# Four fields to one TensorE instruction, with weights on a block diagonal

**Profiler page.** The page is one execution under the profiler, slowest core; times in us unless marked ns, Lnnn a source line. Parts: engine busy times, 40 slices in busy tenths (PEclk is TensorE's granted clock), DMA queues, the critical chain, the costliest instruction groups (busy, mean ns, idle before and its releaser), DMA issues.

```text
span 394.0 us, 1569 instructions
## 1 busy us (share of the span) xinstructions
PE 142.2 (36%) x600; PEld 110.4 (28%) x600; DVE 339.3 (86%) x78; ACT 30.1 (8%) x52; POOL 0.7 (0%) x6
## 2 busy tenths in 40 slices
PE   5995443535253434434352524422522300000000
PEld 3873323324242423233242423322422300000000
DVE  3999999999999999999999999898988989893000
ACT  3121010100001010101010010100000000000000
POOL 0000000000000000000000000000000000000000
DMA  8999999999999999999999999999999999999995
GB/s 289 415 429 435 435 429 442 433 424 442 422 453 437 438 413 434 456 421 456 404 450 450 398 456 440 409 450 427 433 444 427 433 450 404 450 444 409 444 439 231
DMA packets 7398, 167.41 MB, mean 425 GB/s; under 512 B 2272, under 2 KB 2272, under 8 KB 3040
## 3 DMA queue, kind: packets, MB, share of 16 engines
q1 hardware_dynamic: 7248, 167.31, 98.9%
q10 hardware_dynamic: 144, 0.02, 0.0%
HBM read 3.48 MB, written 163.84 MB: 425 GB/s over the span
## 4 chain that ended last, share of the span: by engine, by line
DVE 48%; DMA 32%; issue 10%; PE 1%; SPq 0%; DVEq 0%
DVE ring L130 48%; DMA out_dram<-ring 31%; DMA x_sb<-in_r_inputs_dram 1%; PE proj_ps L177 1%; PE xT_ps L163 1%; SPq L97 0%; DVEq L125 0%; DVEq L122 0%
## 5 line engine op out<-in xcount | busy, mean ns | idle before, releaser
L130 DVE TENSOR_TENSOR ring<-x_sb,proj_ps 128x6400 f32<-128x6400 f32 (+3 forms) x78 | 339.3, 4422 | 20.0 <-DMA out_dram<-ring 13.4
L177 PE MATMUL proj_ps<-w_sb,xT 32*128 32x32 f32 x400 | 94.6, 396 | 168.7 <-DVE ring L130 168.7
L177 PEld LDWEIGHTS proj_ps<-w_sb,xT 32*128 32x128 f32 x400 | 88.9, 323 | 191.0 <-issue 190.6
L163 PE MATMUL xT_ps<-ident,x_sb 128*32 128x128 f32 x200 | 51.7, 414 | 4.4 <-DMA x_sb<-in_r_inputs_dram 4.4
L148 ACT COPY xT<-xT_ps 32x512 f32<-32x512 f32 (+2 forms) x51 | 28.8, 566 | 270.1 <-PE xT_ps L163 270.1
L163 PEld LDWEIGHTS xT_ps<-ident,x_sb 128*32 128x32 f32 x200 | 21.5, 128 | 13.8 <-issue 4.4
L148 ACT ACT_TABLE_LOAD x1 | 1.3, 1283 | 1.2 <-PEq L204 1.2
L109 POOL TENSOR_SCALAR_AFFINE_SELECT ident<-ident 128x128 f32<-128x128 f32 x1 | 0.3, 292 | 0.2 <-POOL ident L107 0.2
L107 POOL MEMSET ident<- 128x128 f32 x1 | 0.2, 204 | 0.3 <-POOLq L204 0.3
L204 POOL MEMSET const-bfloat16-1.0<- 128x1 bf16 x1 | 0.1, 101 | 0.0
L204 POOL MEMSET const-uint8-127<- 128x1 uint8 x1 | 0.1, 101 | 0.0
## 6 DMA issues: line engine op xcount, KB each, us to landing
out_dram<-ring SPq DMA_DIRECT2D x13, 7200.0 KB, 35.6
out_dram<-ring SPq DMA_DIRECT2D x3, 4000.0 KB, 16.9
out_dram<-ring SPq DMA_DIRECT2D x2, 5600.0 KB, 20.7
out_dram<-ring SPq DMA_DIRECT2D x6, 1600.0 KB, 10.3
out_dram<-ring SPq DMA_DIRECT2D x4, 2400.0 KB, 12.3
out_dram<-ring SPq DMA_DIRECT2D x3, 3200.0 KB, 14.1
out_dram<-ring SPq DMA_DIRECT2D x1, 6400.0 KB, 23.0
out_dram<-ring SPq DMA_DIRECT2D x1, 4800.0 KB, 18.1
```

The lines of the kernel that those rows point to most:

```text
L130: nc.vector.tensor_tensor(out=ring[:, slot * ROW:(slot + fields) * ROW].rearrange("p (i j e) -> p i j e", i=fields, e=E), in0=x_sb[:, x_co ...
L163: last = nc.tensor.transpose(xT_ps[:, half + i * P:half + (i + 1) * P], x_sb[:, (a + i) * E:(a + i + 1) * E], ident[:, :])
L177: last = nc.tensor.matmul(proj_ps[:, bank + i * E:bank + (i + 1) * E], xT[:, half + i * P:half + (i + 1) * P], w_sb[:, f * E:(f + 1) * E], ...
```

**Starting point.**

| | before |
|---|---|
| time, median of 3 (lowest to highest) | 396.04 us (395.98 to 396.14) |
| the profiled execution: time, span | 396.05 us, 394.0 us |
| TensorE matmul busy | 142.2 us (36%), 600 instructions |
| TensorE weight load busy | 110.4 us (28%) |
| VectorE busy | 339.3 us (86%), 78 instructions |
| ScalarE busy | 30.1 us (8%) |
| DMA, mean rate | 425 GB/s, 167.41 MB |
| granted TensorE clock | 1.00 |

**Task.**

```python
# inputs x: (512, 50, 32), w: (50, 32, 32), float32
proj = jnp.einsum('bfe,feg->bfg', x, w)          # every field by its own 32x32 matrix
out = proj[:, :, None, :] * x[:, None, :, :]     # every pair of fields
return out.reshape(512, 50 * 50, 32)             # 163.84 MB
```

**Modification.** From lot 2 on, one transpose instruction takes the 128x128 piece of x that holds four fields, which stand below each other on the 128 partitions of the result; one copy moves it, and one matmul with 128 contracted rows and a 128x128 block of weights projects all four. Field f's 32x32 weights stand on partitions 32 x (f mod 4) onward and in columns 32 x f onward, and everything else in the weight tile is zero, so that each such block is block diagonal. VectorE and GpSimd each fill half of that tile with zeros at the start, and ScalarE's queue then issues four loads of weights, one for each group of 32 partitions; the sync queue no longer loads weights. Lots 0 and 1 go as before, from a small tile of their own. Lots end where a tile of 50 fields ends, with a lot of two there, so there are 53 lots for 51.

```diff
--- before.py
+++ after.py
@@ -4,7 +4,10 @@
 
 P = 128
 RING = 27
-LOTS = [1, 3] + [4] * 49
+GROUP = 4
+
+LOTS = [1, 3] + [4] * 11 + [2] + ([4] * 12 + [2]) * 3
+HEAD_LOTS = 2
 BANKS = 6
 IN_FLIGHT = 8
 CHUNKS = [1, 1, 1, 1, 2, 2, 2, 2, 2, 3, 3, 3, 4,
@@ -59,18 +62,22 @@
 
         ring = sb("ring", [P, RING * ROW])
         x_sb = sb("x_sb", [P, TILES * ROW])
-        w_sb = sb("w_sb", [E, ROW])
+
+        w_sb = sb("w_sb", [P, ROW])
+        w_first = sb("w_first", [E, GROUP * E])
         ident = sb("ident", [P, P])
-        xT = sb("xT", [E, 2 * 4 * P])
-
-        xT_ps = ps("xT_ps", [E, 2 * 512])
+        xT_first = sb("xT_first", [E, GROUP * P])
+        xT = sb("xT", [P, 2 * P])
+
+        xT_ps = ps("xT_ps", [P, 2 * 512])
         proj_ps = ps("proj_ps", [P, BANKS * 512])
 
         x_head_loaded = sem("x_head_loaded")
         x_tile_loaded = sem("x_tile_loaded")
         x_loaded = sem("x_loaded")
-        w_head_loaded = sem("w_head_loaded")
-        w_loaded = sem("w_loaded")
+        w_first_loaded = sem("w_first_loaded")
+        w_zero = sem("w_zero")
+        w_loaded = [sem(f"w_loaded{i}") for i in range(GROUP)]
         ident_zero = sem("ident_zero")
         ident_ready = sem("ident_ready")
         transposed = sem("transposed")
@@ -87,7 +94,6 @@
             def _(sp):
                 sp.dma_start(x_sb[:, 0:HEAD], x_rows[:, 0:HEAD]).then_inc(x_head_loaded, 16)
                 sp.dma_start(x_sb[:, HEAD:ROW], x_rows[:, HEAD:ROW]).then_inc(x_tile_loaded, 16)
-                sp.dma_start(w_fields[:, 4:F, :], w_rows[:, 4:F, :]).then_inc(w_loaded, 16)
                 sp.dma_start(x_sb[:, ROW:TILES * ROW], x_rows[:, ROW:TILES * ROW]).then_inc(x_loaded, 16)
 
                 for c, (a, b) in enumerate(chunks):
@@ -104,6 +110,7 @@
 
             @block.gpsimd
             def _(pool):
+                nc.gpsimd.memset(w_sb[:, HEAD:ROW], 0.0).then_inc(w_zero, 1)
                 nc.gpsimd.memset(ident[:, :], 0.0).then_inc(ident_zero, 1)
                 pool.wait_ge(ident_zero, 1)
                 nc.gpsimd.affine_select(out=ident[:, :], in_=ident[:, :], compare_op=ALU.not_equal, fill=1.0,
@@ -111,6 +118,7 @@
 
             @block.vector
             def _(dve):
+                nc.vector.memset(w_sb[:, 0:HEAD], 0.0).then_inc(w_zero, 1)
                 dve.wait_ge(x_head_loaded, 16)
                 dve.wait_ge(x_tile_loaded, 16)
                 freed = 0
@@ -137,15 +145,25 @@
 
             @block.scalar
             def _(act):
-                act.dma_start(w_fields[:, 0:4, :], w_rows[:, 0:4, :]).then_inc(w_head_loaded, 16)
+                act.dma_start(w_first[:, :].rearrange("e (f g) -> e f g", g=E),
+                              w_rows[:, 0:GROUP, :]).then_inc(w_first_loaded, 16)
+                act.wait_ge(w_zero, 2)
+                for i in range(GROUP):
+                    act.dma_start(w_fields[i * E:(i + 1) * E, i:F:GROUP, :],
+                                  w_rows[:, i:F:GROUP, :]).then_inc(w_loaded[i], 16)
                 for n, (a, b) in enumerate(lots):
                     half = (n % 2) * 512
-                    width = (b - a) * P
                     act.wait_ge(transposed, n + 1)
-                    if n >= 2:
+                    if n < HEAD_LOTS:
+                        nc.scalar.copy(xT_first[:, a * P:b * P],
+                                       xT_ps[0:E, half:half + (b - a) * P]).then_inc(xT_ready, 1)
+                        continue
+                    if n >= HEAD_LOTS + 2:
 
                         act.wait_ge(projected, n - 1)
-                    nc.scalar.copy(xT[:, half:half + width], xT_ps[:, half:half + width]).then_inc(xT_ready, 1)
+                    rows = (b - a) * E
+                    nc.scalar.copy(xT[0:rows, (n % 2) * P:(n % 2 + 1) * P],
+                                   xT_ps[0:rows, half:half + P]).then_inc(xT_ready, 1)
 
             @block.tensor
             def _(pe):
@@ -157,37 +175,47 @@
                         pe.wait_ge(xT_ready, n - 1)
                     if a <= F // 2 < b:
                         pe.wait_ge(x_tile_loaded, 16)
-                    if a < F < b:
+                    if a == F:
                         pe.wait_ge(x_loaded, 16)
-                    for i in range(b - a):
-                        last = nc.tensor.transpose(xT_ps[:, half + i * P:half + (i + 1) * P],
-                                                   x_sb[:, (a + i) * E:(a + i + 1) * E], ident[:, :])
+                    if n < HEAD_LOTS:
+                        for i in range(b - a):
+                            last = nc.tensor.transpose(xT_ps[0:E, half + i * P:half + (i + 1) * P],
+                                                       x_sb[:, (a + i) * E:(a + i + 1) * E], ident[:, :])
+                    else:
+                        last = nc.tensor.transpose(xT_ps[0:(b - a) * E, half:half + P], x_sb[:, a * E:b * E],
+                                                   ident[:, :])
                     last.then_inc(transposed, 1)
 
                 def project(n):
                     a, b = lots[n]
-                    half = (n % 2) * 512
                     bank = (n % BANKS) * 512
                     pe.wait_ge(xT_ready, n + 1)
                     if n >= BANKS:
 
                         pe.wait_ge(filled, pieces_until[lots[n - BANKS][1]])
-                    for i in range(b - a):
-                        f = (a + i) % F
-                        last = nc.tensor.matmul(proj_ps[:, bank + i * E:bank + (i + 1) * E],
-                                                xT[:, half + i * P:half + (i + 1) * P],
-                                                w_sb[:, f * E:(f + 1) * E], start=True, stop=True)
+                    if n < HEAD_LOTS:
+                        for i in range(b - a):
+                            last = nc.tensor.matmul(proj_ps[:, bank + i * E:bank + (i + 1) * E],
+                                                    xT_first[:, (a + i) * P:(a + i + 1) * P],
+                                                    w_first[:, (a + i) * E:(a + i + 1) * E], start=True, stop=True)
+                    else:
+                        rows = (b - a) * E
+                        f = a % F
+                        last = nc.tensor.matmul(proj_ps[:, bank:bank + rows],
+                                                xT[0:rows, (n % 2) * P:(n % 2 + 1) * P],
+                                                w_sb[0:rows, f * E:f * E + rows], start=True, stop=True)
                     last.then_inc(projected, 1)
 
                 pe.wait_ge(ident_ready, 1)
                 pe.wait_ge(x_head_loaded, 16)
                 transpose(0)
-                pe.wait_ge(w_head_loaded, 16)
+                pe.wait_ge(w_first_loaded, 16)
                 for n in range(len(lots)):
                     if n + 1 < len(lots):
                         transpose(n + 1)
-                    if n == 2:
-                        pe.wait_ge(w_loaded, 16)
+                    if n == HEAD_LOTS:
+                        for i in range(GROUP):
+                            pe.wait_ge(w_loaded[i], 16)
                     project(n)
```

**After the run.** The edit cost 1.3% of the run time.

| | before | after |
|---|---|---|
| time, median (lowest to highest) | 396.10 us (395.98 to 396.38) | 400.73 us (400.49 to 403.47) |
| ratio after to before | | 1.013, 95% interval 1.0111 to 1.0150 |
| profiled execution: time, span | 396.05, 394.0 us | 403.47, 401.7 us |
| TensorE matmul busy, instructions | 142.2 us, 600 | 51.9 us, 165 |
| TensorE weight load busy | 110.4 us | 33.5 us |

The change made the kernel slower, by 4.6 us between the medians. The profiled execution is the slowest of five: it shows the loss at 7.7 us of span, and the other four have spans of 398.7 to 399.2 us, 4.7 to 5.2 us above 394.0.

What follows compares the result with a forecast made beforehand. The prediction took the stores to bound the kernel, with DMA share at 1.00 or above from 10 to 370 us. It summed 396.0 - 0.3 + 0.5 for some delay = 396.2 us, range 394.6 to 400.8.

Steps and rivals of the forecast that it cites:

- likeliest case: Whole kernel: 396.2 us, nearly unchanged; within 0.2% given 0.38, faster by over 0.2% 0.27, slower 0.35.
- strongest other way: Start: small weight rows wait behind x load and four stores, land near 19 us, engines dry about 5 us; 401 us.
- Stores bound the kernel and TensorE's work is off the path: 10 to 370 us: stores of 163.84 MB keep DMA share at 1.00 or above; fewer transposes and matmul passes give nothing.
- The second transpose shrinks and closes VectorE's gap before field 1, hidden: Start: second transpose call falls from 1.03 to about 0.3 us, closing a 0.45 us gap, hidden behind backed-up loads and stores.
- Weights may land as late as 15.5 us without loss: Before field 4: its two-field store is ready at 18.9 us, while the engines have work until 21.0 us.
- + 0.5 for some delay: Start: 0.5 us added to the sum for some delay; a visible part of the other way's delay given one in three.
- May let the x load start up to 2 us earlier: Start: weights out of the sync queue may let the x load start up to 2 us earlier; little of it booked.
- The 0.3 us that the sum took off for it: Start: the - 0.3 in the sum from 396.0 to 396.2 us.
- The two queues take turns: Start, every engine: turns packet by packet, as the Trainium skill states, would delay weight rows to near 19 us.

**Why the prediction was right or wrong.**

The likeliest case was wrong: 396.2 us was forecast, with 38% for no difference, and 400.73 us was measured, inside the range of 394.6 to 400.8 by a hair. The outcome is the one that the prediction named as its strongest other way, at 401 us, and gave one chance in three: small weight rows that take turns with the load of x and the stores, land near 19 us and leave the DMA engines dry for about 5 us. The slowest execution, the only one whose trace was read, had them at 23.5 us and 8.6 us dry; the other four, with 4.7 to 5.2 us more span than before, fit the 5 us.

**The main cause is where the weights are loaded.** The change moved the loads of the weights from the sync queue, where they stood ahead of the large load of x, to ScalarE's queue, where they share the 16 DMA engines with that load and with the first stores. They are rows of 128 bytes against rows of 19,200 and 6,400 bytes, and the last of them landed at 23.5 us in place of 7.05. Field 4 can't be projected before; VectorE stood still for 11.3 us, the stores ran dry, and 8.6 us of DMA time was idle in the profiled execution, the slowest of five, whose span grew by 7.7 us. DMA time is what bounds this kernel, so it isn't won back. With the same four loads put back into the sync queue, and all else of the change kept, the kernel took 395.88 us, level with the kernel before (ratio 0.9990, 0.9977 to 1.0003). The other way round, the kernel before with nothing changed but its weights in four loads on ScalarE's queue took 396.29, 399.16, 403.68 and 403.78 us: the full loss in two executions of four.

**Stores bound the kernel and TensorE's work is off the path: right.** TensorE's busy time fell from 142.2 to 51.9 us and ScalarE's from 30.1 to 15.5 us for nothing: with the loads in the old place the time is the old one.

**The second transpose shrinks and closes VectorE's gap before field 1, hidden: right.** It takes 0.47 us (the forecast said 0.3) in place of 1.03 for four instructions, and the gap of 0.45 us is gone; no gain shows.

**Weights may land as late as 15.5 us without loss: about right for the changed kernel, too generous elsewhere.** The changed kernel's last load came 8.0 us after that bound, and its span grew by 7.7 us. But in the kernel before with its one load on ScalarE's queue, issued at 1.7 us, the profiled execution had its weights at 14.7 us and lost 1.7 us. The other executions of that kernel lost more, and their landings weren't seen.

**The step that failed: "+ 0.5 for some delay".** The prediction knew that the loads no longer stand ahead of the load of x but beside it, and that they had until 15.5 us. It then took them to be in time, and of two queues that take turns it said only that no row shows them. In the slowest execution the last load came 8 us too late. The delay booked at 0.5 us was the largest term of the sum: the measured median is 4.6 us above the kernel before, and 4.5 us above the forecast. Nothing in the program made the weights land by 15.5 us once their place ahead of the load of x was gone, and that had to be asked before half a microsecond was booked.

**"May let the x load start up to 2 us earlier": no gain.** It was issued 0.47 us earlier, at 1.65 us. In the slowest execution of the changed kernel it landed at 1.65 + 13.3 = 14.9 us, later than the 13.4 us of before. In the three kernels made from the one before with the weights on ScalarE's queue it landed about 1.1 us earlier than before, at 12.2 to 12.4 us, in their fastest executions. The 0.3 us that the sum took off for it shows in no time.

**"The two queues take turns": shown, and it is the last few rows that come late.** The DMA queue rows of the changed kernel for 8 to 10 us, with the load of x under way (packets, MB, share of 16 engines; q1 is the sync queue's, q10 ScalarE's):

```profile
q1 hardware_dynamic: 37, 0.71, 104.7%
q10 hardware_dynamic: 37, 0.00, 1.5%
```

That is one row of 128 bytes for each row of 19,200 bytes. In the three kernels made from the one before with their weights on ScalarE's queue, the same two microseconds have 45 and 45, 40 and 40, and 41 and 43 packets. The Trainium skill, "DMA: Bandwidth & Descriptors", section "Queues, rings and completion order", says that an engine goes round its queues and drains a whole packet from one before it turns to the next. The trace agrees, with one row of the profile for each turn in this stretch.

From 10 to 12 us, q10 had 842 packets through and from 12 to 14 us 332. So by 14 us, before the bound of 15.5, 1,661 of its 1,808 packets were done (the small first load of weights among them). The last 147, 8% of them, took until 23.5 us. From 16 to 18 us it looks like this:

```profile
q1 hardware_dynamic: 152, 0.86, 102.7%
q10 hardware_dynamic: 27, 0.00, 1.1%
```

Why this tail was left in the changed kernel is open: with one load issued at 1.73 us instead, in the fastest execution of six, only 3 packets were left after 14 us.

Being on the other queue isn't the whole of it. The kernel before with its one load issued there at 1.17 us, ahead of the load of x, took only 397.07 us, with the weights at 12.8 us in its fastest execution; issued at 1.73 us, behind it, 399.82 us. The four loads of the change are issued from 1.73 us on, since they wait for the zero fills of their tile. That the late issue adds to the damage is shown: nine of ten early executions lie at 396.10 to 397.43 us (the tenth at 403.13) and all six late ones at 397.83 to 401.77. That four loads add to it is not shown, since the four executions with four early loads, 396.29 to 403.78 us, enclose those six. And the queue is harmless without the large transfers beside it: with the load of x held back until the weights had landed, the loads on ScalarE's queue took 3.3 to 3.9 us, and the kernel 397.23 us.

**What to carry to other kernels.**

Where DMA bounds a kernel, look first at what a change does to the order of the loads, and only then at what it saves on engines that wait anyway. Small loads that the next stage waits for belong in the same queue as the large transfers and ahead of them, or at least ahead of the stores; on a queue of their own, beside these transfers, they were not faster here, and when they landed became a matter of chance. If a load must move, compute the latest landing that does no harm, and unless something in the program makes it land by then, book the whole delay.

**What the runs showed of the hardware.**

**One DMA engine seems to keep the last load open.** The DMA answer of the changed kernel for 14 to 24 us, in 40 slices of 0.25 us:

```profile
GB/s 385 385 412 412 411 462 412 437 411 462 437 437 437 411 437 411 411 411 437 411 411 359 259 160 103 52 27 26 26 26 26 26 26 26 7 13 4 0 0 0
q1 hardware_dynamic: 447, 2.48, 59.5%
q10 hardware_dynamic: 147, 0.02, 1.2%
```

Once most stores are done the rate stays at 26 GB/s for nearly 2 us, which is one sixteenth of the 417 GB/s mean (26.1). That fits a single engine that is still at its share of the stores, with the last rows of the weights in between: from 20 to 22 us, q1 had 18 packets and q10 9. When that was over, from 22 to 24 us, q10 had its last 53 through, beside 3 of q1. If so, the load was open until this engine was done. This is read from the rate; the trace doesn't split the engines.

**The place of the small rows may matter even when they are in time.** With the four loads in the sync queue the kernel took 395.88 us with them ahead of the large load of x and 394.42 us behind it, ratios of 0.9990 (0.9977 to 1.0003) and 0.9963 (0.9946 to 0.9980). The gap of 1.5 us lies in the 1 to 2 us that were expected if the loads ahead of the load of x cost the engines time. In the two profiled executions, with spans of 395.0 and 393.3 us, the DMA share over the first 14 us is the same (0.89 and 0.90) but the rate is 280 against 325 GB/s: 0.63 MB less moved, worth about 1.5 us at 430 GB/s. So the difference arises there; why the engines move less at the same share wasn't tried.

**TensorE's clock had no bearing.** Two executions of the changed kernel ran at a mean granted clock of 0.54, most of the time at the lower of the two levels (1.2 GHz), and took 400.57 and 400.73 us; two others at 1.00 (2.4 GHz) took 400.49 and 400.98 us; the fifth, at 403.47 us, was at 1.00 too. The kernel before, with TensorE busier, was at 1.00 each time. With the four loads back in the sync queue the profile shows the fall, from 1.00 to 0.50 between 14 and 18 us (the clock is the number before the DMA share), after TensorE's last instruction had ended at 13.8 us:

```profile
12.00:14.00 2.00, 0.57 (x3) 0.36 (x3) 2.00 (x2) 0.20 (x1) 0.00 (x0) 1.00 0.82 342
14.00:16.00 2.00, 0.00 (x0) 0.00 (x0) 2.00 (x1) 0.07 (x1) 0.00 (x0) 0.86 0.98 410
16.00:18.00 2.00, 0.00 (x0) 0.00 (x0) 2.00 (x2) 0.00 (x0) 0.00 (x0) 0.50 1.01 422
```

Idleness alone doesn't bring the fall: in the profiled execution of the changed kernel TensorE had nothing to do from 8.3 to 23.7 us, and its clock stood at 1.00 in every stretch of it. What decides was not tried.
